# A two-layer gated block of attention and FFN on one core: key staging and two weight loads moved to GpSimd's queue, and a new hand-written order of steps on every engine

## Chip, cores and metric

The kernel runs on one core of a Trainium2 chip. The metric is device time in microseconds (us), the median of several executions. Lower is better.

## What is computed

The input x has 16 sequences of 128 tokens by 256 features; each has a context of 128 rows by 64. Two layers follow each other, each of them a cross-attention and an FFN with a residual that is scaled by the tanh of a gate:

```python
x = x + tanh(g_x[0]) * (softmax(q k^T / 4) v @ Wc.T + bc)        # q = layernorm(x), 16 heads of 16, 4 key groups, k = v = ctx
x = x + tanh(g_f[0]) * (keep2of4(silu(n @ w_gate) * (n @ w_up)) @ w_down)   # n = layernorm(x), inner size 1024
x = x + tanh(g_x[1]) * (softmax(q k^T / sqrt(8)) v)              # 32 heads of 8, 8 key groups, same ctx
x = x + tanh(g_f[1]) * (sum of the top 2 of 8 SwiGLU experts of 176, weighted, + one shared expert)
```

`keep2of4` keeps the two largest of each four inner values by their size. Matmuls of the first layer run in three products of high and low parts (hi x hi, hi x lo, lo x hi), those of the second in two.

## The kernel before, in words

**Units.** One unit is one layer of one sequence: L = 0 or 1, i = 0 to 15, so 32 units. Units 0 to 3 are layer 0 of sequences 0 to 3; then layer 1 of sequence i and layer 0 of sequence i + 4 alternate; units 28 to 31 are layer 1 of the last four sequences. Each unit has four halves: `attention_1` (norm, query transposes, QK products and their maxima), `attention_2` (scores, exponentials, PV, normalisation and projection), `ffn_1` (norm, up and gate products) and `ffn_2` (hidden activations transposed, down product, residual).

**Order.** Every engine runs the same generators. Where a generator yields, a step ends. The table `TIMES` holds, for each engine, layer and half, one number for each step; a step of unit n is sorted by `SLOT * n + number`, and `merge` writes the steps out in that order. The order on each engine is therefore fixed by the table; across engines only semaphores act. A few one-time parts (`one_hot_1`, `late_constants`, `load_w13`, `load_w2`, `prepare`, `round_keys`, `round_up`, `round_down`, `split_keys`, `split_up`, `split_down`) have one number each. The SP queue has no table: it issues in the order of its own loop.

**Start.** Keys come transposed (`kt_raw`), are rounded to a high part `kh` (it lies in down_hi until the down weights are there) and a low part `kl` (in down_lo). The first two sequences of layer 0 take their keys straight from these. For the others the keys are staged in DRAM: `kd0a` (two copies of the high part, shape 4 x 16 x 2048 each) and `kd0b` for layer 0, `kd1` (three copies, 8 x 8 x 2048 each) for layer 1. In the function `stage_keys` (L335 on) SP issues kd0a, kd0b, the down weights (L343) and the three kd1 copies (L345), and then waits for the first three. Behind that it loads x and the keys of sequence 3 and 2 and on: `load_x` L286, `load_k0` L306 and L308, `load_k1` L314.

**Places that the prediction's steps touch.** GpSimd (POOL): `load_w13` L564 waits for both up weights (`ld_up`) and then issues the 3168 KB of expert weights; L458 and L461 the two rstd operations of a norm; L473 the low part of the queries; L482 and L487 the residual with bias and the copy of the values. TensorE (PE): L751 all transposes; L790 QK; L819, L820 scores of layer 0 and L822 of layer 1; L833 PV; L743, L745, L746 the three products. ScalarE (ACT): L607 rounds the up weights, L659 the exponentials, L615 (in `round_down`) the down weights. VectorE (DVE): L1045 low part of the up weights, L1067 the normalised input, L1123 the residual of attention 0, L1169 which values to keep, L1265 the output y of layer 1 (`f_out`), for which the next `ffn_2` on PE waits.

In the result of `ffn_2` of layer 1, bank `DOWN[1]` holds the sum until y is made of it:

```python
wait_before(pe, "f_out", n)      # before the first transpose of the next unit's ffn_2
```

## Time and profile before

| what | value |
|---|---|
| median of 3 runs | 653.55 us (652.01 to 655.19) |
| span of the profiled execution | 650.6 us; the page gives no device time of its own for it, the three runs lie 1.4 to 4.6 us above the span |
| PE busy | 583.8 us (90%) |
| DVE busy | 471.9 us (73%) |
| ACT busy | 436.7 us (67%) |
| POOL busy | 238.4 us (37%) |
| DMA | 21.44 MB, mean 33 GB/s over the span, 169 and 334 GB/s in the first two of 40 slices |

The page divides the span into 40 slices of 16.3 us and gives for each the busy share of each engine, the granted TensorE clock and the DMA load. The timeline lists instructions in order of time with the idle time before them and what ended it; the table of windows sums the busy time of each engine in a stretch. A busy PE is modelled: matmuls are pipelined, and rows that overlap by their duration follow each other at the distance of their starts.

### The profile page before, as it was taken

To read this page: it belongs to the slowest core of one execution; us is meant where nothing else is said; L and a number is where in the kernel's file an instruction comes from. 1 tells how busy PE (TensorE), PEld (TensorE's weight loads), DVE (VectorE), ACT (ScalarE), POOL (GpSimd) and SP (SyncE) were. 2 spreads that over 40 slices of the span, in tenths; PEclk is the share of its full clock that TensorE was granted. 3 is DMA by queue.
4 is the path that set the end of the run, shared out by engine and by line. 5 is a ranking of instruction groups with operands and counts; after the bars stand their busy time and mean duration, and the time that the engine had idled before them with its cause. 6 is when DMAs were issued, how large, how long until landed. Compare 5 with 4: busy or idle time off the path is not lost.

```text
span 650.6 us, 10817 instructions
## 1 busy us (share of the span) xinstructions
PE 583.8 (90%) x3552; PEld 450.4 (69%) x3552; DVE 471.9 (73%) x1152; ACT 436.7 (67%) x812; POOL 238.4 (37%) x498
## 2 busy tenths in 40 slices
PE   2644788999999999999999999999999999999886
PEld 1222566777878777777878787777778786767675
DVE  5351878686969788796869697887969696966444
ACT  3251755677776877676777868776777778678952
POOL 4440435261534334251615343342515152341120
PEclk9965999999999999999999999999999999999999
DMA  5842006000000000000000000000000000000000
GB/s 169 334 152 74 8 17 109 18 10 17 15 22 9 22 14 20 8 18 17 18 19 16 19 9 22 14 19 9 19 8 11 8 11 10 10 8 2 10 8 17
DMA packets 24694, 21.44 MB, mean 33 GB/s; under 512 B 9872, under 2 KB 23680, under 8 KB 23744
## 3 DMA queue, kind: packets, MB, share of 16 engines
q1 hardware_dynamic: 22272, 15.14, 8.1%
q0 software_dynamic: 1888, 4.87, 2.5%
q10 hardware_dynamic: 480, 0.75, 0.5%
q8 instruction: 29, 0.48, 0.3%
q14 instruction: 25, 0.20, 0.1%
HBM read 12.61 MB, written 5.24 MB: 27 GB/s over the span
## 4 chain that ended last, share of the span: by engine, by line
PE 64%; ACT 13%; POOL 8%; DVE 7%; issue 7%; ACTq 0%; DVEq 0%; POOLq 0%
PE bank L743 12%; PE bank L751 12%; PE bank L746 11%; PE bank L790 7%; PE bank L833 7%; PE bank L745 5%; PE bank L822 4%; ACT L659 3%; POOL rt L549 3%; ACT pt L659 2%; ACT L697 2%; PE bank L819 2%; PE bank L820 2%; PE bank L912 1%; POOL a_rs L461 1%
## 5 line engine op out<-in xcount | busy, mean ns | idle before, releaser
L659 ACT ACTIVATE pt<-bank 128x512 f32<-128x512 f32 x192 | 109.3, 602 | 9.0 <-PE bank L822 5.5
L1093 DVE TENSOR_REDUCE mx<-bank 128x4 f32<-128x512 f32 x128 | 86.1, 684 | 8.3 <-PE bank L790 7.5
L708 ACT ACTIVATE ht_hi<-bank 128x512 fp32r<-128x512 f32 (+1 forms) x96 | 50.5, 543 | 61.4 <-PE bank L751 60.7
L743 PE MATMUL bank<-w_r,at_hi 128*128 128x352 f32 x256 | 88.3, 346 | 3.5 <-DVE work L1201 0.9
L458 POOL TENSOR_SCALAR a_ve<-a_mv 128x1 f32<-128x1 f32 x32 | 9.1, 284 | 216.0 <-DVE a_mv L1063 215.1
L746 PE MATMUL bank<-w_r,at_lo 128*128 128x352 f32 x256 | 82.2, 323 | 0.0
L1138 DVE SCALAR_TENSOR_TENSOR work<-bank,cw,work 128x176 f32<-128x176 f32 x128 | 45.3, 396 | 42.4 <-ACT work L725 28.4
L1232 DVE TENSOR_TENSOR ht_lo<-bank,ht_hi 128x512 fp32r<-128x512 f32 (+1 forms) x96 | 58.0, 618 | 18.4 <-ACT ht_hi L708 18.3
L1093 DVE TENSOR_REDUCE q0b<-bank 128x4 f32<-128x512 f32 x64 | 42.6, 688 | 36.6 <-PE bank L790 36.4
L822 PE MATMUL bank<-qt,k 128*128 128x512 f32 x128 | 54.1, 443 | 7.4 <-DMA qt<-mt 3.3
L743 PEld LDWEIGHTS bank<-w_r,at_hi 128*128 128x128 f32 x256 | 48.4, 189 | 15.4 <-DVE work L1201 5.8
L743 PE MATMUL bank<-up_hi,at_hi 128*128 128x512 f32 x128 | 55.5, 433 | 0.0
L751 PE MATMUL bank<-ident,work 128*128 128x128 f32 x336 | 50.5, 275 | 4.5 <-DVE work L1138 2.5
L790 PE MATMUL bank<-k,qt 128*128 128x512 f32 x128 | 49.6, 426 | 2.4 <-ACT qt L643 1.9
L745 PE MATMUL bank<-up_lo,at_hi 128*128 128x512 f32 x128 | 50.9, 397 | 0.0
L746 PE MATMUL bank<-up_hi,at_lo 128*128 128x512 f32 x128 | 50.7, 396 | 0.0
L743 PE MATMUL bank<-w_r,ht_hi 128*128 128x256 f32 x208 | 50.2, 281 | 0.0
L746 PE MATMUL bank<-w_r,ht_lo 128*128 128x256 f32 x208 | 49.9, 279 | 0.0
L833 PE MATMUL bank<-pt,v 128*32 128x512 f32 x384 | 49.6, 619 | 0.0
L746 PEld LDWEIGHTS bank<-w_r,at_lo 128*128 128x128 f32 x256 | 48.2, 188 | 1.9
L751 PEld LDWEIGHTS bank<-ident,work 128*128 128x128 f32 x336 | 40.2, 141 | 13.5 <-DVE work L1138 3.7
L517 POOL TENSOR_TENSOR work<-work,keep 128x512 f32<-128x512 f32 x32 | 37.3, 1166 | 25.0 <-DVE keep L1169 25.0
(163 smaller groups left out, 1540.0 us busy)
## 6 DMA issues: line engine op xcount, KB each, us to landing
w_r<-in_w POOLq DMA_DIRECT2D x1, 3168.0 KB, 11.1
x<-in_x SPq DMA_DIRECT2D x16, 128.0 KB, 2.1
work<-in_w_up SPq DMA_DIRECT2D x2, 1024.0 KB, 6.1
k<-kd SPq DMA_DIRECT2D x128, 12.0 KB
out<-y SPq DMA_DIRECT2D x16, 128.0 KB, 1.7
w_r<-in_w POOLq DMA_DIRECT2D x1, 1536.0 KB, 7.1
kd0a<-down_hi SPq DMA_DIRECT2D x2, 512.0 KB
pt<-in_w_down SPq DMA_DIRECT2D x1, 1024.0 KB, 22.4
```

The costliest lines, as they stand in the source:

```text
L659: act.activation(pt[:, g, :], PV[g % 2][:, :], ACT.Exp, scale=float(HD[L]) ** -0.5)\
L708: act.activation(ht_hi[:, 4 * t:4 * t + cols // P, :], DOWN[b][:, 0:cols].rearrange("p (k t) -> p k t", t=P), ACT.Copy)\
L743: pe.matmul(o, a_hi, w_hi, start=first, stop=False, skip_group_check=free)
L745: pe.matmul(o, a_hi, w_lo, start=False, stop=False, skip_group_check=free)
L746: return pe.matmul(o, a_lo, w_hi, start=False, stop=last, skip_group_check=free)
L751: last = pe.transpose(o[:, P * k:P * (k + 1)], src(k), ident[:, :])
L790: pe.matmul(QK[(1 + m) % 2][:, :], qt[b][:, t, P * j:P * (j + 1)], k_[:, 4 * t:4 * t + 4, :].rearrange("p g t -> p (g t)"), start=True, st ...
L822: last = pe.matmul(o, k1[c][:, g, :], qt[b][:, g // 4, :], start=True, stop=True)
L833: last = pe.matmul(PV[0][BLK * g:BLK * (g + 1), :], vv[:, 4 * t + g, :], pt[:, 4 * t + g, :], start=t == 0, stop=t == tiles - 1, skip_grou ...
L1093: dve.tensor_reduce(o, QK[(1 + m) % 2][:, :].rearrange("p (g t) -> p g t", t=T), AX.X, ALU.max, negate=True).then_inc(S["a_r"], step)
L1138: last = dve.scalar_tensor_tensor(out=hid[b][:, EI * e:EI * (e + 1)], in0=o[:, EI * k:EI * (k + 1)], scalar=cw[b][:, e:e + 1], in1=sg[b][: ...
L1232: dve.tensor_tensor(ht_lo[:, r, :], DOWN[b][:, 0:cols].rearrange("p (k t) -> p k t", t=P), ht_hi[:, r, :].bitcast(F32), ALU.subtract).then ...
```

## The change

SP no longer issues the three kd1 copies and the down weights. GpSimd does, in two new one-time parts, `stage_keys_1` and `load_down`. All tables are new; units 0 to 5 and 27 to 31 have own absolute numbers (`OWN`), which replace the slot number plus the table's. On TensorE the wait for the transposed FFN input now belongs to the step that uses it. GpSimd's wait at the end of `late_constants` is gone (PE and ACT wait for these constants themselves), and ACT's `round_down` now also waits for the layer 0 staging.

```diff
         TIMES = {
             "Pool": {
-                (0, 0): [-12726, -11933, -8176, 2795, 4595],
+                (0, 0): [-8434, -3962, -3935, 4667, 5504],
...
-                "load_w13": [61],
+                "stage_keys_1": [15650],
+                "load_down": [24817],
+                "load_w13": [33596],
...
+        OWN = {
+            "Pool": {
+                (0, 0): [-6372, -6371, -6370, -6038, 2225],
...
-                    steps += [(SLOT * n + t, n, h, run) for t in TIMES[name][h, L]]
+                    own = OWN[name].get((n, h))
+                    steps += [(t, n, h, run) for t in own or [SLOT * n + t for t in TIMES[name][h, L]]]
...
                 sp.dma_start(kd0b.rearrange("g d n -> (g d) n"), kl.bitcast(F32)).then_inc(S["scratch_k0"], 16)
-                sp.dma_start(down_raw, w_down.rearrange("(k p) n -> p k n", p=P)).then_inc(S["ld_down"], 16)
-                for a, part in enumerate((kh, kh, kl)):
-                    sp.dma_start(kd1[:, a], part.bitcast(F32)).then_inc(S["scratch_k1"], 16)
                 sp.wait_ge(S["scratch_k0"], 16 * 3)
...
-                pool.wait_ge(S["c_late"], 12)
                 yield
...
+            def stage_keys_1():
+                pool.wait_ge(S["c_kh"], 2)
+                pool.wait_ge(S["c_kl"], 2)
+                for a, part in enumerate((kh, kh, kl)):
+                    pool.dma_start(kd1[:, a], part.bitcast(F32)).then_inc(S["scratch_k1"], 16)
+                yield
+
+            def load_down():
+                pool.wait_ge(S["c_kl"], 2)
+                pool.dma_start(down_raw, w_down.rearrange("(k p) n -> p k n", p=P)).then_inc(S["ld_down"], 16)
+                yield
...
             def round_down():
+                act.wait_ge(S["scratch_k0"], 16 * 3)
                 act.wait_ge(S["scratch_k1"], 16 * 3)
...
                 turn(UP[0], lambda k: f_xn[:, P * k:P * (k + 1)], KT).then_inc(S["f_xt_ps"], 1)
-                yield
-                wait(pe, "f_at_hi", n)
-                wait(pe, "f_at_lo", n)
                 if L == 0:
                     for c in range(2):
                         yield
+                        if c == 0:
+                            wait(pe, "f_at_hi", n)
+                            wait(pe, "f_at_lo", n)
```

Three places show what the new numbers do to the order.

**GpSimd, in units 0 to 2.** In these rows q0a belongs to the queries, w_r<-in_w is the load of the expert weights, kd<-down_hi and kd<-down_lo the layer 1 staging, pt<-in_w_down the down weights. Before:

```order
L473 TENSOR_TENSOR q0a<-a_xn,q0a 128x16x16 [waits a_q_hi]
L564 DMA w_r<-in_w 128x2x3168 [waits ld_up]
L482 TENSOR_TENSOR xr<-x_0,bcg 128x256 [waits c_vec,ld_x0]
L487 COPY v_0<-ct 128x4x16 [waits ld_ct0]
L458 TENSOR_SCALAR a_ve<-a_mv 128x1 [waits a_mvd]
L461 TENSOR_TENSOR a_rs<-a_ve,neg_half 128x1 [waits a_veps]
L473 TENSOR_TENSOR q0a<-a_xn,q0a 128x16x16 [waits a_q_hi]
```

Now:

```order
L667 TENSOR_TENSOR xr<-x_1,bcg 128x256 [waits ld_x1]
L751 DMA kd<-down_hi 8x8x2048 [waits c_kl,c_kh]
L751 DMA kd<-down_hi 8x8x2048
L751 DMA kd<-down_lo 8x8x2048
L643 TENSOR_SCALAR a_ve<-a_mv 128x1 [waits a_mvd]
...
L658 TENSOR_TENSOR q0a<-a_xn,q0a 128x16x16 [waits a_q_hi]
L756 DMA pt<-in_w_down 128x8x256 [waits c_kl]
L761 DMA w_r<-in_w 128x2x3168 [waits ld_up]
L643 TENSOR_SCALAR f_ve<-f_mv 128x1 [waits f_mvd]
L646 TENSOR_TENSOR f_rs<-f_ve,neg_half 128x1 [waits f_veps]
```

The load of the expert weights went from behind unit 0's queries to behind unit 2's; the staging stands between unit 1's residual and unit 2's norm, and the two weight loads directly ahead of unit 0's FFN norm.

**TensorE, at unit 0's FFN and unit 2's QK.** The rows `k0a,qt` with a wait for ld_k00 are unit 2's QK, the rows with up_hi and up_lo unit 0's up and gate products. Before:

```order
L751 MATMUL bank<-ident,f_xn 128x128 [waits f_norm,c_lo,c_hi]
L751 MATMUL bank<-ident,f_xn 128x128
L790 MATMUL bank<-k0a,qt 128x512 [waits a_qt,ld_k00]
L790 MATMUL bank<-k0a,qt 128x512
L833 MATMUL bank<-pt,v_1 32x512 [waits a_e,v0_done]
L833 MATMUL bank<-pt,v_1 32x512 x3
L743 MATMUL bank<-up_hi,at_hi 128x512 [waits f_at_lo,f_at_hi]
```

Now:

```order
L949 MATMUL bank<-ident,f_xn 128x128 [waits f_norm,c_lo,c_hi]
L949 MATMUL bank<-ident,f_xn 128x128
L941 MATMUL bank<-up_hi,at_hi 128x512 [waits f_at_lo,f_at_hi]
...
L949 MATMUL bank<-ident,on 128x128 [waits a_on]
L949 MATMUL bank<-ident,on 128x128
L949 MATMUL bank<-ident,q0a 128x128 [waits a_q_lo,a_q_hi,a_r]
L949 MATMUL bank<-ident,q0a 128x128 x3
L941 MATMUL bank<-up_hi,at_hi 128x512 [waits f_sg0]
L943 MATMUL bank<-up_lo,at_hi 128x512
L944 MATMUL bank<-up_hi,at_lo 128x512
L988 MATMUL bank<-k0a,qt 128x512 [waits a_qt,ld_k00]
```

Fifteen up and gate matmuls of unit 0 (twelve in the gap of the rows and at its upper edge, three at its end) and unit 1's PV now stand ahead of unit 2's QK, where before none of the fifteen did.

**VectorE, in the middle of the kernel, around the output y of a layer 1 unit.** keep and both belong to the layer 0 unit behind it. Before:

```order
L1169 TENSOR_TENSOR keep<-lead,lose 128x512 [waits f_lead0]
L1265 SCALAR_TENSOR_TENSOR y<-bank,tg,xr 128x256 [waits st_y,f_y]
L1060 BN_STATS f_stat<-xr 128x6 [waits a_out]
L1063 BN_AGGR f_mv<-f_stat 128x2 [waits f_stats]
L1154 TENSOR_TENSOR lose<-work 128x2x128 [waits f_abs1,f_keep0]
L1157 TENSOR_TENSOR pmax<-work 128x256
L1158 TENSOR_TENSOR pmin<-work 128x256
L1067 TENSOR_SCALAR f_xn<-xr,f_mv,f_rs 128x256 [waits f_rstd]
```

Now:

```order
L1354 TENSOR_TENSOR lose<-work 128x2x128 [waits f_abs1,f_keep0]
L1267 TENSOR_SCALAR f_xn<-xr,f_mv,f_rs 128x256 [waits f_rstd]
L1357 TENSOR_TENSOR pmax<-work 128x256
L1358 TENSOR_TENSOR pmin<-work 128x256
L1362 TENSOR_TENSOR both<-pmin,pmax 128x128 [waits f_pairs1]
L1363 TENSOR_TENSOR both<-pmin,pmax 128x128
L1293 TENSOR_REDUCE mx<-bank 128x4 [waits a_m]
L1465 SCALAR_TENSOR_TENSOR y<-bank,tg,xr 128x256 [waits st_y,f_y]
L1369 TENSOR_TENSOR keep<-lead,lose 128x512 [waits f_lead1]
```

y moved behind the norm, the comparisons and one of the next unit's maxima. On TensorE the last down matmul of the layer 1 unit now stands six rows ahead of the transpose that waits for y (two score matmuls, one QK, two transposes between them), where before twelve rows with eight query transposes, six score matmuls and two QK stood there. Counted over the whole kernel, the places at which TensorE goes from a run of transposes to another kind of matmul fell from 208 to 160, in a pair of units in the middle from 13 to 9.

## Rows read from the trace of the kernel before

**Rows 1.** The page, section 2: busy tenths of PE and granted clock, 40 slices.

```profile
PE   2644788999999999999999999999999999999886
PEclk9965999999999999999999999999999999999999
```

**Rows 2.** Windows: us; busy (count) of PE, PEld, DVE, ACT, POOL; clock, DMA share, GB/s.

```profile
0.00:38.00 38.00, 17.31 (x54) 9.02 (x55) 17.58 (x35) 14.89 (x23) 15.76 (x44) 1.00 0.69 237
38.00:62.00 24.00, 9.39 (x28) 4.37 (x27) 7.72 (x9) 5.06 (x9) 6.53 (x5) 0.50 0.35 116
62.00:140.00 78.00, 67.92 (x394) 50.93 (x393) 61.38 (x137) 48.52 (x84) 33.35 (x62) 0.98 0.19 33
140.00:540.00 400.00, 392.56 (x2480) 311.39 (x2479) 317.57 (x794) 293.89 (x558) 156.44 (x328) 1.00 0.05 15
540.00:600.00 60.00, 56.10 (x348) 42.21 (x349) 43.55 (x112) 45.86 (x87) 18.55 (x42) 1.00 0.03 8
600.00:650.60 50.60, 40.47 (x258) 32.47 (x257) 24.07 (x70) 28.48 (x53) 7.78 (x18) 1.00 0.04 12
```

**Rows 3.** Timeline, 42 to 63 us: PE at unit 2's QK and unit 0's FFN.

```profile
44.72 0.66 PE L751 MATMUL bank<-ident,f_xn 128*128 128x128 f32 x2 [1.79 <-DVE f_xn L1067]
57.42 1.19 PE L790 MATMUL bank<-k0a,qt 128*128 128x512 f32 x2 [12.04 <-issue]
...
60.40 0.80 PE L743 MATMUL bank<-up_hi,at_hi 128*128 128x512 f32 x1
61.00 0.63 PE L745 MATMUL bank<-up_lo,at_hi 128*128 128x512 f32 x1
61.42 0.63 PE L746 MATMUL bank<-up_hi,at_lo 128*128 128x512 f32 x1
...
62.17 0.39 PE L743 MATMUL bank<-up_hi,at_hi 128*128 128x512 f32 x1
62.40 0.40 PE L745 MATMUL bank<-up_lo,at_hi 128*128 128x512 f32 x1
```

**Rows 4.** Timeline of SP's DMA queue, 22 to 55 us: time in the queue's issue.

```profile
22.37 1.26 SPq L340 DMA_DIRECT2D kd0a<-down_hi  x2
25.66 17.25 SPq L345 DMA_DIRECT2D kd<-down_hi  x2
54.44 0.42 SPq L308 DMA_DIRECT2D k0b<-kd0b  x1
```

**Rows 5.** The tile kd, 0 to 62 us: min/median/max ns, first and last start.

```profile
L345 SPq DMA_DIRECT2D kd<-down_hi x2: 2322/8602/14883, 25.7 to 40.6; - x2
```

**Rows 6.** Windows of 22 to 40 us, columns as in rows 2.

```profile
22.00:32.00 10.00, 7.96 (x24) 3.52 (x24) 4.58 (x6) 4.08 (x8) 5.38 (x15) 1.00 1.04 406
34.00:40.00 6.00, 4.02 (x16) 2.35 (x16) 3.85 (x7) 5.31 (x7) 2.74 (x3) 0.84 0.25 98
```

**Rows 7.** Timeline, 19 to 43 us: POOL, PE and DVE at the start.

```profile
19.20 0.98 POOL L564 DMA_DIRECT2D w_r<-in_w  x1 [9.90 <-DMA work<-in_w_up]
23.53 0.79 PE L819 MATMUL bank<-qt,k0a 128*128 128x512 f32 x1 [3.95 <-ACT pt L659]
34.91 0.48 DVE L1123 SCALAR_TENSOR_TENSOR xr<-bank,tg,xr 128x256 f32<-128x256 f32 x1 [1.08 <-PE bank L746]
38.00 4.99 DVE L1045 TENSOR_TENSOR up_lo<-work,up_hi 128x2048 fp32r<-128x2048 f32 x2
```

**Rows 8.** Timeline of PE in the middle: a run of transposes, then down products.

```profile
318.69 0.36 PE L743 MATMUL bank<-down_hi,ht_hi 128*128 128x256 f32 x1
318.89 0.28 PE L745 MATMUL bank<-down_lo,ht_hi 128*128 128x256 f32 x1
319.00 0.28 PE L746 MATMUL bank<-down_hi,ht_lo 128*128 128x256 f32 x1
```

**Rows 9.** Timeline of 311 to 315 us: y, and PE's transpose that waits for it.

```profile
311.48 0.48 DVE L1265 SCALAR_TENSOR_TENSOR y<-bank,tg,xr 128x256 f32<-128x256 f32 x1 [0.24 <-PE bank L746]
314.66 0.63 PE L751 MATMUL bank<-ident,work 128*128 128x128 f32 x4
```

More of the change, by code:

```diff
@@ L203, in flamingo_block @@
-                "load_w13": [61],
-                "load_w2": [80360],
+                (0, 0): [-8434, -3962, -3935, 4667, 5504],
+                (0, 1): [-16381, -16380, -16379, -3320],
+                (1, 0): [23064],
+                (1, 1): [-11340],
+                (2, 0): [36332, 38587, 47291, 52752, 55415],
+                (2, 1): [33873, 34310, 40177, 40178, 40398, 42369, 43752, 43772, 43773],
+                (3, 0): [57898, 59834, 60068],
+                (3, 1): [42284],
+                "one_hot_1": [-13658],
@@ L211, in flamingo_block @@
-                (2, 0): [48564, 54697, 56775, 59277, 61858],
-                (2, 1): [49748, 54795, 55454, 56580, 58664, 59330],
-                (3, 0): [60865, 74180, 75237],
-                (3, 1): [59488, 61027, 74290, 75390, 75654, 75655, 78503],
-                "prepare": [2709],
-                "round_keys": [5972],
-                "round_up": [38364],
-                "round_down": [56819],
+                (0, 0): [540, 4888, 5686],
+                (0, 1): [-1598, -1091, 3805, 5504],
@@ new lines, in flamingo_block @@
+                (1, 0): [7314, 19508, 22499, 28332, 28427, 28428, 34625, 36690],
+                (1, 1): [12599, 19317, 23049, 23635, 28030, 28031, 30267, 32142, 32143, 33243, 34866, 35339],
+                (2, 0): [45385, 54544, 55104, 60187, 63183],
+                (2, 1): [53144, 56591, 56592, 56749, 57564, 59554],
+                (3, 0): [70151, 74283, 75391],
+                (3, 1): [59960, 61281, 74343, 75042, 75314, 76890, 80244],
+                "prepare": [6505],
+                "round_keys": [13727],
@@ L573, in load_w2 @@
                 yield
-            merge("Pool", (attention_1, attention_2, ffn_1, ffn_2), (one_hot_1, late_constants, load_w13, load_w2))
+            merge("Pool", (attention_1, attention_2, ffn_1, ffn_2), (one_hot_1, late_constants, stage_keys_1, load_down, load_w13, load_w2))
         @block.scalar
@@ L903, in ffn_1 @@
                     yield
+                    wait(pe, "f_at_hi", n)
+                    wait(pe, "f_at_lo", n)
                     c0 = 2 * E * EI
```

75 lines of the change are left out of this document (58 added, 17 removed), and 165 rows, old and new, of tables (OWN, TIMES).

## Prediction, on record before the changed kernel was run

> **What bounds the kernel now.** I read the slices first, then the windows, then the timeline of the start queue by queue. The slices [rows 1] show three kernels in one: a start in which PE is busy 2 to 7 tenths of the time and its granted clock falls to 0.5, a long middle at 9, and an end at 8. The windows put numbers to it [rows 2]. PE sits idle 20.7 us of the first 38, 14.6 of the next 24 (at a granted clock of 0.50, the 1.2 GHz level), 10.1 of 78 up to 140 us, only 7.4 of the 400 us of the middle, 3.9 of 60 and then 10.1 of the last 50.6. So the middle is bounded by TensorE's own work, and a change can win much only at the start, something at the end, and in the middle only by making PE's stream shorter.
>
> At the start two things hold PE. First, GpSimd waits 9.90 us for the up weights only to issue the load of the expert weights [rows 7]. Unit 1's norm stands behind that; ACT's exponentials of unit 0 stand behind unit 1's queries, and PE shows 3.95 us of idle time for them [rows 7]. Second, and larger: PE transposes unit 0's FFN input at 44.72, and then stands 12.04 us until unit 2's QK can start at 57.42 [rows 3]. The page calls it "issue", but the wait is on that unit's keys: SP issues the last of their loads at 54.44 [rows 4]. SP was late since its queue took 17.25 us to take two kd1 copies [rows 4], of which the first was held 14.9 us, until the second started at 40.6 [rows 5]. The windows say why [rows 6]: from 22 to 32 us the DMA engines are full (share 1.04, 406 GB/s), from 34 to 40 they carry 98 GB/s at a share of 0.25, so four of 16 engines still work on something while twelve rest. That fits kd0a, whose shape has four groups.
>
> **The change, part by part.**
>
> *GpSimd's wait.* load_w13 moves behind unit 2's queries, when the up weights have long landed. The 9.90 us go. PE gets of it what its chain got: the 3.95 us ahead of the score matmul [rows 7], and about 0.5 us of queueing behind it. Unit 0's attention residual, at 34.91 before [rows 7], comes at about 30.5. What is late next is the low part of the up weights on DVE (4.99 us, 38.00 to 42.99 before [rows 7]); it moves up by some 7 us since it no longer stands behind unit 2's norm, and ends near 36. Unit 0's FFN norm now stands behind it: about 2.3 us for its five small operations.
>
> *Two weight loads ahead of that norm.* GpSimd issues the down and expert weights right before the FFN's rstd. The one such issue in the trace took 0.98 us [rows 7]; I take 2 us for both. So unit 0's FFN input is transposed at about 40.5 instead of 44.72, and its first product can start near 41.5. These bytes now come after the keys' staging. Per engine they are some 5 us of traffic at the pace of the full window, and their users (the down weights some 10 us later, the expert weights in unit 4's FFN) are late enough, so I cost them at nothing more.
>
> *The staging.* SP is free for kd0a when the first keys are issued and no longer waits for unit 0's residual and values: near 20.5 instead of 22.37 [rows 4]. The drain of kd0a took from 22.37 to 40.6 [rows 4, 5], 18.2 us, beside the expert weights: 3168 KB over 16 engines, 198 KB each. Now kd1 runs beside it in their place: 1536 KB in eight groups, 192 KB each on eight engines. I take the same 18.2 us, so kd0a is down near 38.7. The lower bound, if kd1 came onto other engines, is 1 MB at 98 GB/s [rows 6], 10.7 us, and an end at 31; the upper bound is that nothing gets faster. Behind it SP issues x, ct and eight key loads, ten at 0.42 us and a small gap, 4.6 us; before, the last issue at 54.44 plus 0.42 was followed by the QK 2.6 us later [rows 3, 4]. Keys of unit 2: 38.7 + 4.6 + 2.6 = 45.9 us.
>
> The Trainium skill speaks against this part: "DMA: Bandwidth & Descriptors", section "Issuing engines are not separate DMA queues", says that DMAs of several issuing engines run on the same 16 engines, and that a second issuer saves only issue time, usually small beside the transfer. Here the trace shows issue time that isn't small, 17.25 us [rows 4], because SP's queue was full. By the rule alone the sum would be that of the first rival below.
>
> *PE's order.* Twelve up and gate matmuls, two groups of transposes and three more matmuls now come before unit 2's QK. At the slow level such matmuls follow each other at 0.42 us, at the fast one at 0.23 [rows 3]. After a pause they start slow: 12 x 0.42 is 5.0 us, with transposes some 6, so PE reaches the QK near 47 us, a little after the keys. Both ends agree, and PE ends the two QK near 48. Before, the same work (fifteen up matmuls included) was done at about 60.40 plus 15 matmuls at 0.23 to 0.42, near 64.5. **Start: -16.5 us.** Bounds: -10 (GpSimd held longer, clock slow throughout) and -21.
>
> *62 to 140 us.* 10.1 us of idle [rows 2]; units 2 to 5 have own numbers. Nothing in the rows says that a given stall goes; I take -2, bounds +2 and -6.
>
> *The middle.* Each time PE goes from transposes to other matmuls, the first one takes longer: 318.69 to 318.89 is 0.20, the next distance 0.11 [rows 8], so 0.09 us. The new order has 48 such places fewer (160 for 208): 48 x 0.09 = 4.3 us, over all 32 units. **-4.3 us.** The 7.4 us of idle in the middle [rows 2] bound what waits could give back; a new wait is a rival. The FFN wait on PE that is now part of the next step stands at the same place, and costs nothing.
>
> *The end.* 14.0 us of idle in the last 110 [rows 2]. The last unit's chain can't be filled by anything; units 27 to 31 have own numbers. I take -3, bounds +2 and -7.
>
> *The waits added or taken away* on GpSimd (c_late) and ACT (scratch_k0) cost nothing: the first is on memsets done by then, the second lands before the down weights, for which ACT waits in any case.
>
> **Sum.** -16.5 - 2 - 4.3 - 3 = -25.8 us on a span of 650.6: 624.8. The median of the runs, 653.55, lies 3.0 above the span, so 627.8; I say **628 us**.
>
> **The rivals.**
>
> 1. *Issue is not what counts.* kd1 and kd0a fill the same engines, and the keys of unit 2 come as late as before, near 57. Then the start wins only the fifteen matmuls done meanwhile (3.5 us at 0.23) and what little of GpSimd's wait shows. With the other terms: 650.6 - 3.5 - 9.3 + 3 = 641. For: the engines were full from 22 to 32 us [rows 6]. Against: from 34 to 40 twelve rested, and the second kd1 issue began only at 40.6 [rows 5], so keys queued behind it. Chance 0.10.
>
> 2. *GpSimd is held as SP was.* If its own queue fills, the 14.9 us [rows 5] fall on it at unit 1 and perhaps again ahead of the FFN's rstd. Unit 0's FFN would start near 50 to 53 instead of 41.5: about 10 us of the start's gain are lost, 638. Against: the expert weights, twice as much as kd1, took it 0.98 us [rows 7]. Chance 0.12.
>
> 3. *Slower than before: y comes late in the middle.* Before, y was made at 311.48 and PE's transpose that waits for it came at 314.66, 3.2 us later [rows 9]. Now only two score matmuls, one QK and two transposes, 0.9 us, stand between the last down matmul and that transpose, and on DVE y stands behind norm, four comparisons and a maximum of 0.3 to 0.7 us each, 2.5 us. If DVE gets to these only when the sum is ready, 2.5 + 0.5 for y less 0.9 is 2.1 us per pair, twelve times 25: all gains are gone, 653. From 2.2 us per pair on, if the maximum's QK comes late as well, it is slower: 2.6 us would give 659. For: DVE is busy 79% of the middle [rows 2]. Against: these steps don't depend on y, and DVE can do them while PE runs 26 down matmuls. Chance 0.05. Another 0.03 goes to smaller losses of this kind that leave it within 0.5%.
>
> 4. *The orders do less.* Start as forecast, but middle and end change nothing since other waits take their place: 650.6 - 16.5 + 3 = 637. Chance 0.2.
>
> The forecast's case, with its own bounds, has 0.5.
>
> **The numbers.** The likeliest case gives 628. Its unknown costs reach down to about 614 (start -21, 62 to 140 -6, end -7, middle -6) and cases 1, 2 and 4 up to 641. Range 614 to 642: outside are the slower case, the cases of hardly any gain, and tails of the others. A measurement of this kernel can tell about 0.5% (3.3 us) from no change: faster by more 0.92, within 0.03, slower 0.05.
>
> **What would show it.** SP issues kd0a near 20.5 us and has unit 2's key loads out by 44; no DMA issue on SP is held for more than some 2 us. GpSimd shows no wait of 9.90 us, and its four new issues take about 1 us each. PE's 12.04 us before unit 2's QK are gone or under 3, with the QK near 47. The windows up to 62 us show some 16 us less idle than before. In the middle a pair of units takes 0.3 to 0.4 us less than now, and PE's transpose after y waits under 0.3 us. Wrong it would be if the keys land after 52, if GpSimd's issues take more than 5 us, or if PE shows a wait on y of 1 us or more in each pair.

## The result, and the profile after

The changed kernel takes **647.54 us** (median of 7 runs, 646.15 to 650.89) against 653.55 us for the kernel before, run beside it (7 runs, 650.78 to 655.66): a ratio of 0.9913, 95% interval 0.9884 to 0.9942. That is faster, by 6.0 us or 0.9%, and clear of the noise. The forecast said 628, with a range of 614 to 642. The sign was right, the size was four times too large, and the measured time lies above the range.

The slices of the changed kernel, to be laid beside [rows 1]:

```profile
PE   2674898999999999999999999999999999999896
PEclk9957999999999999999999999999999999999999
```

Its windows (columns as in [rows 2]):

```profile
0.00:38.00 38.00, 18.43 (x57) 10.76 (x58) 23.06 (x34) 15.66 (x25) 16.34 (x46) 0.90 0.64 160
38.00:62.00 24.00, 12.78 (x41) 7.83 (x41) 4.40 (x14) 5.81 (x10) 5.11 (x9) 0.64 0.66 235
62.00:140.00 78.00, 71.19 (x416) 53.33 (x415) 65.76 (x146) 50.25 (x88) 38.94 (x69) 0.98 0.19 35
140.00:540.00 400.00, 384.10 (x2459) 310.68 (x2459) 314.38 (x794) 291.04 (x557) 160.58 (x324) 1.00 0.05 15
540.00:600.00 60.00, 56.88 (x358) 43.86 (x357) 45.30 (x114) 46.36 (x89) 17.16 (x38) 1.00 0.03 10
600.00:644.00 44.00, 35.31 (x230) 28.41 (x228) 19.47 (x55) 24.76 (x46) 6.71 (x16) 1.00 0.03 10
```

PE's idle time up to 62 us went from 35.3 to 30.8 us (38 - 18.43 and 24 - 12.78): 4.5 us less, not 16. From 62 to 140 us it went from 10.1 to 6.8, in the last stretch (540 us to the end) from 14.0 to 11.8. In the middle it **doubled**, from 7.4 to 15.9 us. These add up to only 1.5 us less idle time; the other 5.1 of the 6.6 us by which the span shrank are busy time of PE, 583.8 us before and 578.7 now. So the start gained little, the middle gave back in waits what a shorter stream of PE had won, and what is left is small.

PE at unit 0's FFN and unit 2's QK, against [rows 3]:

```profile
45.79 0.77 PE L941 MATMUL bank<-up_hi,at_hi 128*128 128x512 f32 x1 [1.02 <-DVE at_lo L1383]
...
52.21 0.39 PE L944 MATMUL bank<-up_hi,at_lo 128*128 128x512 f32 x1
61.25 1.19 PE L988 MATMUL bank<-k0a,qt 128*128 128x512 f32 x2 [8.65 <-DMA k0b<-kd0b]
```

The fifteen up and gate matmuls now come ahead of the QK, as the order says, and are through at 52.6. But the QK then stands 8.65 us for its keys and starts at 61.25, 3.8 us **later** than before (57.42). SP's queue and GpSimd's, against [rows 4] and [rows 7]:

```profile
21.02 4.20 SPq L529 DMA_DIRECT2D kd0a<-down_hi  x2
25.26 2.08 SPq L531 DMA_DIRECT2D kd0b<-down_lo  x1
49.71 0.34 SPq L475 DMA_DIRECT2D x<-in_x  x1
...
54.93 0.42 SPq L497 DMA_DIRECT2D k0b<-kd0b  x1
```

```profile
20.05 1.43 POOL L751 DMA_DIRECT2D kd<-down_hi  x2
21.46 0.55 POOL L751 DMA_DIRECT2D kd<-down_lo  x1
...
38.79 1.03 POOL L756 DMA_DIRECT2D pt<-in_w_down  x1
39.83 0.73 POOL L761 DMA_DIRECT2D w_r<-in_w  x1
```

SP isn't held by issues any more: kd0a and kd0b are out by 27.3. Yet x, the load behind SP's wait for them, is issued at 49.71, since kd0a and kd0b have landed only then: 28.7 us after kd0a's issue, where the forecast took 18.2. The windows of the stretch, with the DMA share and GB/s last:

```profile
34.00:38.00 4.00, 3.31 (x9) 2.10 (x10) 4.00 (x2) 1.57 (x4) 0.00 (x0) 0.50 0.30 80
38.00:42.00 4.00, 3.16 (x12) 0.90 (x11) 1.42 (x6) 1.67 (x3) 3.90 (x6) 0.50 0.40 129
42.00:46.00 4.00, 2.27 (x11) 1.38 (x8) 1.07 (x4) 1.78 (x4) 0.42 (x2) 0.50 1.03 374
46.00:50.00 4.00, 4.00 (x10) 3.14 (x11) 0.27 (x1) 1.39 (x2) 0.00 (x0) 0.50 1.08 426
```

From 34 to 38 us a tail of about five engines' worth drains at 80 GB/s; then w_down and w13 fill all engines while it still isn't done. The window of 22 to 32 us belongs beside the first of [rows 6]. There the engines were as full and carried 406 GB/s, here 174:

```profile
22.00:32.00 10.00, 5.76 (x26) 3.10 (x26) 5.27 (x9) 6.37 (x7) 3.53 (x16) 0.93 1.00 174
```

The table of waits of PE over the whole run (us in total, times, longest) has new lines for the middle, and the timeline shows the first of them:

```profile
PE bank L949 <- DVE y L1465: 6.6, 10, 0.7
PE bank L941 <- DVE ht_lo L1432: 6.0, 15, 0.6
PE bank L988 <- ACT qt L841: 4.5, 11, 0.6
```

```profile
308.66 0.68 DVE L1293 TENSOR_REDUCE mx<-bank 128x4 f32<-128x512 f32 x1
309.26 0.47 DVE L1465 SCALAR_TENSOR_TENSOR y<-bank,tg,xr 128x256 f32<-128x256 f32 x1
```

y stands on DVE behind a maximum of 0.68 us, and PE's transpose, which came 3.2 us after y before [rows 9], waits 0.7 us for it in most pairs. Between 140 and 540 us, the three lines come to 15.4 us (6.6, 5.2 and 3.6); before, all of PE's waits that the table names there came to 3.4. Nine pairs of units took 322.70 us before (y at 203.93 and 526.63), 35.86 each; now 324.77 (200.85 to 525.62), 36.09 each. The forecast had 0.3 to 0.4 us less. The windows from y to y hold the same nine pairs and show both sides, before and now:

```profile
203.93:526.63 322.70, 317.20 (x1999) 251.07 (x1998) 255.52 (x639) 237.25 (x451) 125.27 (x262) 1.00 0.05 15
200.85:525.62 324.77, 311.44 (x1998) 252.55 (x1998) 255.05 (x640) 235.02 (x451) 129.92 (x260) 1.00 0.05 15
```

PE is busy 5.8 us less and idle 7.8 us more.

### The profile page after: what moved, and what is told of

It reads as the page before. It is cut to its first block, busy times and chain, and to the rows that moved or that the text cites. A ratio compares the mean times of both kernels' runs of the same rounds, so it can differ in the third digit from the quotient of the medians.

```text
span 644.0 us, 10817 instructions
## 1 busy us (share of the span) xinstructions
PE 578.7 (90%) x3552; PEld 454.9 (71%) x3552; DVE 472.4 (73%) x1152; ACT 433.9 (67%) x812; POOL 244.8 (38%) x502
## 4 chain that ended last, share of the span: by engine, by line
PE 64%; DVE 14%; ACT 8%; DMA 5%; SPq 4%; issue 3%; POOL 1%; DVEq 0%; ACTq 0%; POOLq 0%
PE bank L941 14%; PE bank L944 13%; PE bank L949 10%; PE bank L1031 7%; PE bank L988 6%; PE bank L943 6%; PE bank L1020 4%; DMA kd0b<-down_lo 4%; ACT L857 2%; DVE mx L1293 2%; ACT pt L857 2%; SPq L488 1%; DVE ht_lo L1432 1%; DVE pmin L1358 1%; PE bank L1112 1%
## 5 line engine op out<-in xcount | busy, mean ns | idle before, releaser
L949 PEld LDWEIGHTS bank<-ident,work 128*128 128x128 f32 x336 | 38.3, 141 | 20.2 <-issue 11.0
L643 POOL TENSOR_SCALAR a_ve<-a_mv 128x1 f32<-128x1 f32 x32 | 7.7, 240 | 117.9 <-DVE a_mv L1263 116.8
L941 PE MATMUL bank<-w_r,ht_hi 128*128 128x256 f32 x208 | 52.2, 286 | 0.0
L1020 PE MATMUL bank<-qt,k 128*128 128x512 f32 x128 | 46.2, 415 | 0.8 <-DMA qt<-mt 0.5
```

What stands on the lines that cost most here:

```text
L941: pe.matmul(o, a_hi, w_hi, start=first, stop=False, skip_group_check=free)
L949: last = pe.transpose(o[:, P * k:P * (k + 1)], src(k), ident[:, :])
L1020: last = pe.matmul(o, k1[c][:, g, :], qt[b][:, g // 4, :], start=True, stop=True)
```

## The experiments

Times are medians; the ratio is to the kernel before on the same chip, with its 95% interval. That kernel took 652.2 to 654.2 us in the five sets. The changed kernel is called "the change" below. w13 are the expert weights (3168 KB), w_down the down weights; wc products are the projection at the end of an attention, ao_lo the low part of their input, f_xn the normalised input of an FFN, up_lo the low part of the up weights, a_rs the rstd of an attention's norm.

### Whose queue: staging back on SP, loads that wait

**1. Staging and w_down back on SP** (w13 still late, all orders new).

```diff
+                sp.dma_start(down_raw, w_down...)            # in SP's stage_keys, as before
+                sp.dma_start(kd1[:, a], part...)             # three times
-            merge("Pool", ..., stage_keys_1, load_down, load_w13, load_w2))
+            merge("Pool", ..., load_w13, load_w2))
```

> The changed kernel with one part undone: the three kd1 copies and the down weights are issued by SP again, where they stood before; the new order of steps and the late load of the expert weights stay. Theory A (the keys of unit 2 came late because kd1 runs beside kd0a, and the two weight loads beside their tail; who issues is second): without the expert weights beside it kd0a drains sooner, but SP is held by kd1 again; keys of unit 2 at 52 to 58 us, total within 3 us of the changed kernel's 647.5. Theory B (taking the issue off SP is what gave the 6 us): keys later than 61 us, total about 653.

646.94 us, ratio 0.9886 (0.9842 to 0.993): no measurable difference from the change (0.9913). SP had unit 2's key loads out by 47.1, 8 us earlier than the change, and still the QK started at 61.67. The tile k0b shows the time from issue to landing, and the timeline PE's wait:

```profile
DMA to landing us min/median/max: 3.6/6.4/14.9
```

```profile
61.67 1.19 PE L991 MATMUL bank<-k0a,qt 128*128 128x512 f32 x2 [13.70 <-DMA k0b<-kd0b]
```

The same loads took 1.6 to 4.0 us in the kernel before. Keys issued early came late all the same, with w13's 3168 KB under way. Theory A had the total right, but the keys too early (52 to 58 us).

**2. w_down and w13 issued only when kd0a and kd0b have landed. 3. The same, and kd1 too.**

```diff
             def load_down():
                 pool.wait_ge(S["c_kl"], 2)
+                pool.wait_ge(S["scratch_k0"], 16 * 3)        # 2 and 3; numbers behind v of unit 0
             def stage_keys_1():
+                pool.wait_ge(S["scratch_k0"], 16 * 3)        # 3 alone
```

> The changed kernel, but GpSimd issues the down and expert weights only when kd0a and kd0b have landed (behind unit 2's values, where it had nothing to do for 17.8 us). Theory A: the tail of kd0a and kd0b no longer shares its engines, so SP's wait ends near 46 instead of 49.7 and the key loads aren't slowed; keys of unit 2 near 53 to 55 instead of 61, total 5 to 7 us lower, 641 to 643. Rival (kd0a's tail is bound by itself): no change, 647.

> As the one before, and kd1 as well is issued only after kd0a and kd0b have landed. Theory A: kd0a drains alone in about 11 us from 21, SP's wait ends at 33 to 35, keys of unit 2 near 41, before TensorE asks for them; the start is then bound by unit 0's FFN input, whose first product stood at 45.8; total 10 to 14 us lower, 634 to 638. Rival (staging is slow by itself, whatever runs beside it): SP's wait still ends after 42, total no more than 3 us below the second kernel.

648.39 us (0.9913, 0.9879 to 0.9947) and 645.90 us (0.9872, 0.9837 to 0.9908). What they give is the landing of kd0a and kd0b, read at SP's next issue: 46.26 us with kd1 beside them, and with nothing beside them:

```profile
38.98 0.33 SPq L475 DMA_DIRECT2D x<-in_x  x1
```

```profile
34.00:36.00 2.00, 1.31 (x5) 0.82 (x4) 2.00 (x2) 0.60 (x1) 0.00 (x0) 0.50 0.26 106
```

So 18 us are what kd0a, with kd0b behind it, takes **alone**, from 28 us on at a share near 0.26, four engines of 16. kd1 on the other queue adds 7 us, the weight loads 3.5 more (49.71). Neither run gained what theory A had (641 to 643 and 634 to 638), since the loads that had waited then ran beside unit 2's keys (landing in up to 12.3 us in run 3).

**4. Everything behind unit 2's keys**: kd1, w_down and w13 wait for `ld_k0[0]` to show them.

> The kernel after the change, but GpSimd issues the copies of kd1 and the loads of w_down and w13 only when unit 2's keys have landed. Theory A (unit 2's keys come late for two reasons: kd0a's copies take 18 us by themselves, as in the run where all three waited for them, where they ended at 39.0 us, and the key loads behind them then take 10 us instead of 2 because the weight loads run beside them): kd0a done at 39, keys loaded by 43, the key products of unit 2 no longer wait for keys, start by 52 to 54 instead of 61.2, time 6 to 8 us below the changed kernel's (640 to 642). Rival B (the products start near 60 whatever the keys do, since in three kernels with other queues they always did, so another wait stands behind this one): keys by 43 all the same, the products wait on something else until 58 or later, time 645 to 648.

644.66 us (0.9878, 0.9844 to 0.9912). The wait on keys is gone and the QK starts at 53.02 instead of 61.25, as theory A said; the total missed its 640 to 642. The next wait took most of the gain: the scores of unit 2 stood 6.63 us for a copy on ACT, behind its rounding of w_down, whose own wait (7.45 us) was named as one on unit 3's last keys. Both had something: the keys were the wait, and another one stood close behind.

### The parts of the change alone, on the kernel before

**5. w13 late, alone. 6. kd1 and w_down on GpSimd's queue, alone.**

```diff
-                "load_w13": [61],
+                "load_w13": [31825],                         # 5: behind q0a of unit 2
```

```diff
-                sp.dma_start(kd1[:, a], part...)             # 6: and w_down; GpSimd issues them
+                "stage_keys_1": [24994],
+                "load_down": [24995],
```

> The kernel before, with only the load of w13 moved behind q0a of unit 2 on GpSimd, as the change does (no other order, no staging moved). My prediction's reason (GpSimd's 9.9 us wait ahead of this issue is felt by TensorE as 3.95 us before the first scores): 3 to 4 us less, 649 to 651. Rival (the late load runs beside the key loads of unit 2 and makes them land later, as it seems to in the changed kernel): the wait on the keys grows by as much, 653 to 656.

> The kernel before, with only kd1's copies and w_down's load moved from SP's queue to GpSimd's, behind v of unit 1 (no other order, w13 early as before). My prediction's reason (SP held 17.25 us by them is what makes the keys late): SP free by 30 to 39, keys of unit 2 by 45, 6 to 10 us less, 643 to 648. Theory now (kd0a's own copies, four engines wide and slowed by kd1's beside them, end at 40 to 47 whoever issues kd1): gain 2 to 5 us, 648 to 652, and SP waits for scratch_k0 until 40 or later.

658.74 us (1.0078, 1.0049 to 1.0107) and 659.28 us (1.0090, 1.0055 to 1.0125). **Each makes the kernel before 5 us slower.** In 5, PE's first wc product came at 27.67 instead of 33.93, and then all of it was lost and more: key loads took up to 17.3 us to land, and QK began at 62.84.

```profile
DMA to landing us min/median/max: 2.4/5.6/17.3
```

In 6, SP's next issue behind kd0a came at 56.37, neither at 30 to 39, as the prediction's reason had it, nor at 40 to 47, as my newer one did, and both had expected a gain; in the kernel before it came at 44.8, held by issues.

```profile
56.37 0.33 SPq L288 DMA_DIRECT2D x<-in_x  x1
```

The reading that fits these runs: on one queue kd1 stands **behind** kd0a and leaves its four engines alone; on two, both are served at once, and kd0a, which nobody can do without, gets only a part. The Trainium skill has this rule in "DMA: Bandwidth & Descriptors", section "Queues, rings and completion order": each DMA engine goes round the queues that have work for it. Runs 3, 2 and 6 agree with it (39.0, 46.3, 56.4 us); how the shares fall was not measured, and run 6 moves kd1 and w_down together, so it does not tell one from the other.

**7. The orders alone**: the change with staging on SP and w13 early, as before.

```diff
-                "load_w13": [33596],                         # from run 1
+                "load_w13": [61],
```

> The change's step orders alone: staging and w_down on SP as before, and w13 issued early at before's place in GpSimd's order. If late w13 costs in this order what it costs in the old one (5 us, from the runs on the kernel before): 640 to 643, better than the whole change. If the early issue's hold of GpSimd (9.9 us of waiting for w_up) costs the start as much as it gives the keys: 645 to 648.

**641.55 us** (0.9810, 0.9769 to 0.9851): 11.8 us gained, twice what the whole change gains. Staging's issue holds SP for 17.72 us as before, GpSimd waits 7.68 us for w_up, PE stands 5.78 us ahead of unit 0's scores; and all the same unit 2's QK starts without a wait on keys, since unit 0's FFN, which now stands ahead of it, ends only then:

```profile
58.06 0.70 PE L991 MATMUL bank<-k0a,qt 128*128 128x512 f32 x2
```

Run 1 is this kernel with w13 late, 5.4 us slower, the same price as in run 5 (5.1). The change is run 1 with staging on GpSimd, 0.6 slower, within the uncertainty. So: orders -11.8, late w13 +5.4, staging +0.6, together -5.8, the 6 us that the change gains. These are differences of medians of different sets, each good to some 2.5 us; by the ratios they are -12.4, +5.0 and +1.8.

### Where kd0a's 18 us come from

**8. kd0a as eight copies of 16 rows**, in the change; **9. the same in the kernel before**, and nothing else.

```diff
                 for a in range(2):
-                    sp.dma_start(kd0a[:, a], kh.bitcast(F32)).then_inc(S["scratch_k0"], 16)
+                    for g in range(G0):
+                        sp.dma_start(kd0a[g, a], kh[HD0 * g:HD0 * (g + 1), :].bitcast(F32)).then_inc(S["scratch_k0"], 16)
```

> The kernel after the change, but each copy of kd0a is issued as four copies of 16 rows of 8 KB, one for each group, instead of one copy with four groups outermost. Theory A (a copy is spread over as many of the 16 DMA engines as its outermost dimension has steps: with nothing but kd0a under way the share stood at 0.26 and 106 GB/s, about four engines of 16): the eight copies end by 30 to 33 us instead of 49.7, x and the key loads of unit 2 follow before the weight loads are issued at 39, the 8.6 us wait on the keys is gone, products at 51 to 53, time 639 to 642. Rival (the 106 GB/s is the rate of this SBUF to DRAM path with its 8 KB rows, not of four engines): copies still end at 45 or later, time as after, 646 to 648.

> The kernel before, with only kd0a's two copies as eight copies of 16 rows. Theory A (kd0a's spread over four engines is what made unit 2's keys late in the kernel before too, where SP was held 17 us by kd1's issues behind it): kd1's copies still have eight groups outermost and SP still issues them, so SP is held less, 4 to 8 us instead of 17, keys of unit 2 land by 45, the 12 us wait on them falls to under 5: 646 to 650. If SP's own issue of the kd1 copies is what held it, whatever kd0a does: SP held 12 us or more, time within 2 us of before, 652 to 655.

642.21 us (0.9838, 0.9801 to 0.9875) and 646.42 us (0.9912, 0.9878 to 0.9946). **On the kernel before, this edit of one loop gains as much as the whole change.** There unit 2's key loads begin at 41.15 instead of 48.22, and QK's wait falls from 12.04 to 4.93 us; from 24 to 32 us, with w13 beside the copies, the engines carried 414 GB/s at a share of 1.05. In the change, beside kd1, the eight copies held SP for 14.46 us and landed at 40.28, not by 33 as theory A had it, with the engines at 176 GB/s from 24 to 40 us; QK still waits 3.37 us for keys and starts at 55.44:

```profile
21.01 14.46 SPq L530 DMA_DIRECT2D kd0a<-down_hi  x8
35.51 0.52 SPq L533 DMA_DIRECT2D kd0b<-down_lo  x1
40.28 0.35 SPq L475 DMA_DIRECT2D x<-in_x  x1
```

That an outermost dimension of fewer than 16 steps, 4 in kd0a's shape, confines a DMA to at most as many engines is stated by the Trainium skill, "DMA: Bandwidth & Descriptors", section "Rules for kernel authors"; the share of 0.26 in run 3 agrees.

**10. y's number before the first maximum**, in the change; **11. with 8 and 10 together**.

```diff
-                (3, 1): [58216, 59267, 62031, 66061, 69539, 72658, 74148, 76997, 83187],
+                (3, 1): [58216, 59267, 62031, 66061, 69539, 72658, 74148, 76997, 82110],
```

> The changed kernel with one number moved: y of a layer 1 unit stands ahead of the next unit's first maximum on VectorE, instead of behind it. Theory (the wait on y, 6.6 us in ten pairs, is lost time of TensorE's stream): that wait falls under 1 us, total 4 to 6 us lower, about 642. Rival (TensorE's stream in the middle is held by the next wait, on the maximum or on ht_lo): total within 2 us of 647.5.

> Both: kd0a as eight copies of 16 rows, and y's last addition of layer 1 ahead of the next unit's first maximum on VectorE. If the two losses are separate places (A): the gains add, 6 to 8 us and 4.4 us below the changed kernel, 634 to 638. If the middle absorbs what the start gives (B: a pacing engine other than TensorE there): no better than 640.

643.12 us (0.9827, 0.9792 to 0.9863) and 637.46 us (0.9759, 0.9717 to 0.9800). One number in a table is worth about 4.4 us (medians of two sets); in run 10 the wait on y falls from 6.6 us to 0.4 in the stretch of the middle, and nine pairs take 321.35 us, 35.71 each, 3.4 us less than in the change. So of the 0.7 us that each pair waits, the time shows 0.4. With both, the gains of 8 and 10 add (-5.3 and -4.4, together -10.1). The profile of 11 has a loss of its own, which that of 8 lacks: VectorE got unit 2's x only at 31.2, and PE stood 6.1 us for unit 1's maxima behind that. Runs 2 and 10, where kd1 is also issued at 20 us, show it too (30.7, 29.8); the change, 8, and all runs with a later kd1 don't have it. The traces show how little decides it: SP issues this x at 20.0 us in all five. Where kd1's first copy is issued at 19.6 (2, 10, 11), x lands in 9.7 to 11.2 us, where it is issued at 19.8 or 20.05 (8, the change), in 2.3.

```profile
31.22 0.43 DVE L1262 BATCH_NORM_STATS2 a_stat<-x 128x6 f32<-128x256 f32 x1 [12.85 <-DMA x<-in_x]
```

**12. kd1 only when kd0a and kd0b have landed**, added to 11.

```diff
-                "stage_keys_1": [15650],
+                "stage_keys_1": [22833],
             def stage_keys_1():
+                pool.wait_ge(S["scratch_k0"], 16 * (2 * G0 + 1))
```

> The kernel with kd0a as eight copies and y moved, and in addition GpSimd issues kd1's copies only when kd0a and kd0b have landed (about 10 us later). Theory A (two sets of copies that read the same 64 partitions share one rate: with both under way the engines stood at a share of 1.0 and only 142 to 196 GB/s, while kd0a beside w13 in the changed copy of the kernel before gave 400 GB/s; and x of unit 2, issued at the same time as kd1, lands late behind them, at 31.2 us in that run): SP is held under 5 us by kd0a instead of 14.5, kd0a has landed by 33 instead of 40.3, x of unit 2 lands by 26, no 6 us wait of TensorE on q0b before 32 us, time 2 to 5 us below that kernel's, 632 to 636. Rival (the rate belongs to each copy out of SBUF, kd1 or not): kd0a still ends at 38 or later, time 636 to 639.

635.14 us (0.9719, 0.9679 to 0.9759). SP is held 4.5 us, all has landed at 30.33, and x comes at 22.2:

```profile
30.33 0.35 SPq L475 DMA_DIRECT2D x<-in_x  x1
```

```profile
22.23 0.43 DVE L1263 BATCH_NORM_STATS2 a_stat<-x 128x6 f32<-128x256 f32 x1 [3.86 <-DMA x<-in_x]
```

```profile
21.00:30.00 9.00, 5.14 (x25) 2.43 (x23) 4.63 (x8) 4.98 (x8) 3.19 (x14) 0.95 0.91 193
```

The last row sharpens the theory: also with almost nothing beside them, these copies fill the engines to a share of 0.91 at only 193 GB/s. So it isn't the second set of copies that brings the rate down. Copies out of these 64 partitions went at about this rate with or without it, and in run 8 kd0a had to share it with kd1 (176 GB/s for all traffic). Why the rate is this one, no run tells.

### Keys first, and a wait in the wrong place

**13. Unit 2's norm later on VectorE**, added to 12. **14. Keys first**: kd1 waits for unit 2's keys, w_down and w13 for unit 3's. **15. 14 with the norm later. 16. As 15, but w13 at 20 us.**

```diff
-                (2, 0): [25383, 26697, 29508, 49556, 49557, 52394, 52395],
+                (2, 0): [30725, 30726, 33470, 49556, 49557, 52394, 52395],     # 13, 15, 16: VectorE; in 15 and 16 GpSimd's part too
```

```diff
             def stage_keys_1():
+                pool.wait_ge(ld_k0[0], 16 * 20)              # 14 to 16
             def load_down():
+                pool.wait_ge(ld_k0[1], 16 * 20)              # 14 to 16, number 41600; w13 behind it in 14 and 15
```

> The last kernel, and on VectorE the norm of unit 2 (statistics, mean, normalising) moved behind ao_lo and xr of unit 0, where it stood ahead of them and normalising took 2.03 us beside GpSimd's memset. If the wait of 3.4 us before the first wc product of unit 0 is for ao_lo behind that normalising (A): the wait falls to about 1, up_lo starts 2 us earlier, the first FFN product by 44 instead of 45.8, 1 to 2 us less than the last kernel. If the clock and the other engines set this stretch (B): same within 0.5 us.

> From the kernel in which kd1 follows kd0a: kd1's copies now wait for the landing of unit 2's keys, and the loads of w_down and w13 for unit 3's. Theory (what runs on another queue at the same time takes its share from the keys, what waits does not): SP issues unit 2's eight key loads from 31.2 in 3.5 us instead of 13, landed by 37; TensorE's wait of 4.85 us on them is gone, unit 3's keys land by 52, no wait on keys at all, time 3 to 5 us less than that kernel's, 630 to 632. Rival (another wait takes its place, w_down or w13 arriving late for ACT's rounding before its copy of qt, as in the run where all loads followed the keys): 633 to 636.

> The same, and unit 2's norm on VectorE behind ao_lo and xr of unit 0, with GpSimd's share of it behind its memsets, so that they no longer run beside up_lo (in the run that moved only VectorE's part two selections on GpSimd took 2.3 us each instead of 0.3 and f_xn came 3.2 us late). The first FFN product comes 2 to 3 us earlier, at 41 to 42 instead of 43.7, and nothing gives it back: 1.5 to 2.5 us less than the kernel beside it. If this stretch is given back at a later wait: equal within 0.5.

> The kernel with keys first and norm later, but w13 issued at 20 us beside kd0a's eight copies, not after the keys. Theory: 3.2 MB beside 1.5 MB at 400 GB/s take 12 us, kd0a lands at 31 to 33 instead of 30, unit 2's keys by 39, still ahead of their product at 49 to 51; x of unit 2 lands up to 5 us later, which the later norm can bear to 28 us: equal to the kernel beside it within 1 us, or up to 3 us slower if x comes after 28.

636.76 (0.9740, 0.9699 to 0.9780), 638.29 (0.9766, 0.9729 to 0.9804), 638.96 (0.9773, 0.9741 to 0.9804) and 642.40 us (0.9823, 0.9790 to 0.9855): none better than 12. In 13 the wait before the first wc product did fall, from 3.34 to 0.98 us, but GpSimd's memsets slid beside up_lo, two selections took 2.3 us each instead of 0.3, kd1 and f_xn came behind them, and PE stood 3.19 us for f_xn. In 14 unit 2's keys land in 1.6 to 1.7 us and nobody on PE waits for them; my own wait on GpSimd stood ahead of unit 3's norm instead, and VectorE, and PE behind it, stood for that:

```profile
52.70 1.02 POOL L760 DMA_DIRECT2D pt<-in_w_down  x1 [11.79 <-DMA k0b<-kd0b]
```

The second pair of unit 2's QK:

```profile
57.27 1.36 PE L992 MATMUL bank<-k0a,qt 128*128 128x512 f32 x2 [7.65 <-DVE q0b L1297]
```

15 has the same wait; 16 tells w13 early (3.4 us slower than 15: kd0a landed at 35.0 instead of 30.5, and all behind it moved).

**17. Keys first, the waits behind a_rs of unit 3**: 12 with kd1 behind unit 2's keys and w13 alone behind unit 3's. **18. The same with the norm later**, GpSimd's part of it behind its memsets.

```diff
-                "load_w13": [33596],
+                "load_w13": [42649],
             def load_w13():
+                pool.wait_ge(ld_k0[1], 16 * 20)
```

> From the kernel in which kd1 follows kd0a: kd1's copies wait for the landing of unit 2's keys, w_down is issued behind them as there (38 us), and only w13 waits for unit 3's keys, behind a_rs of unit 3 on GpSimd, not ahead of it as in the run that was slower because GpSimd stood 11.8 us in that wait and VectorE's norm of unit 3 waited 7.6 us for it. Theory (keys ahead of all other transfers, and nobody behind the waits): the 4.85 us wait on unit 2's keys and the 7.65 us behind GpSimd's are both gone, key products of unit 2 at 48 to 49, time 3 to 5 us under the kernel with kd1 second: 630 to 632. Rival (ACT's rounding of w_down, or w13, comes late instead): 634 to 637.

> The same with unit 2's norm later on VectorE and GpSimd. The first FFN product at 42.5 instead of 43.7 and nothing behind it waits: 1 to 1.5 us less than the kernel beside it, 629 to 631. If the early stretch is given back by a later wait, as it was in the run on the kernel with kd1 second (+1.6 us): 632 to 634.

**633.25 us** (0.9683, 0.9651 to 0.9714) and **632.93 us** (0.9683, 0.9651 to 0.9714): 21 us faster than the kernel before and some 14 faster than the change, by one loop, two waits and a few numbers. Run 17 lies between its theory (630 to 632) and its rival (634 to 637), run 18 where the early stretch is given back (632 to 634). PE has no wait on the first layer's keys left in the first 140 us. But of the 4.85 us that waited for keys in 12, the medians show 1.9, which their intervals don't separate, and the traces next to nothing (spans 632.0 and 631.8). Unit 0's FFN and QK now follow each other without a gap, and yet QK of unit 2 starts only 0.2 us earlier than in 12 (52.98):

```profile
52.78 0.70 PE L992 MATMUL bank<-k0a,qt 128*128 128x512 f32 x2
```

The windows of 12 and 17 say where the wait went:

```profile
38.00:54.00 16.00, 8.58 (x41) 5.54 (x41) 4.17 (x12) 5.97 (x10) 4.51 (x9) 0.93 1.13 309
38.00:54.00 16.00, 13.34 (x44) 8.14 (x43) 4.73 (x15) 6.31 (x11) 4.57 (x9) 0.58 0.83 182
```

For much the same matmuls (41 and 44), PE was busy for 8.6 us at a granted clock of 0.93 in 12, with the wait beside them, and for 13.3 us at 0.58 in 17: the slower clock fills the place of the wait. Why the clock differs was not tested, and each figure is that of one profiled execution. In 18 the QK starts at 50.12, but the time is the same: 17 and 18 can't be told apart. In 18, PE then waits 1.50 and 1.25 us at unit 2's scores and runs at 0.57 from 58 to 66 us, where 17 has 1.00.

## Why the prediction was wrong

**What bounds the kernel: right.** The middle is TensorE's own, the start is what can be won: the best kernel's 21 us come mostly from there (in run 17's trace nine pairs take 321.44 us, only 1.3 less than before). "Four of 16 engines still work on kd0a" was right too, and the most valuable sentence of the text: but it was used only to explain the hold, not asked as a question, why four?

**The staging and the late weight loads: the step that failed.** It took kd0a's 18.2 us as untouched by kd1 beside it, since the bytes per engine (192 for 198 KB) were the same as w13's. It then let the loads of w_down and w13 run "at nothing more". Measured: 18 us alone, 25 beside kd1, 28.7 with the weight loads; and key loads that landed in 1.6 to 4.0 us in the kernel before took 2.0 to 6.2 in the change and up to 17.3 in run 5. Keys of unit 2 came at 61 instead of 45.9. Moving the staging was worth nothing measurable (0.6 us the wrong way), and the late w13, forecast as a gain of some 4 us ahead of the score matmuls and no cost, made the kernel 5.4 us slower on balance (run 1 against run 7). The error was one of accounting, twice. The same bytes per engine are not the same time: from 22 to 32 us full engines carried 406 GB/s while w13 ran beside kd0a [rows 6], and 174 while kd1 did. And what had to be asked was what is served ahead of what. In these runs the one queue kept an order that the second gave up. By that reading SP's 17.25 us of hold [rows 4], which looked like a loss, were in part kd0a's protection. Run 6 shows that without the new orders this part alone makes it slower.

**Rival 1 had the mechanism** (the same engines, keys as late as before), was given 0.10, and its 641 was 6 us short as well: it still counted 3.5 us for matmuls moved forward and 9.3 for the other terms. Against it the text put that kd1's second issue began only at 40.6, so keys queued behind it. That was true, and beside the point. The rule beside it, in the Trainium skill's "DMA: Bandwidth & Descriptors", section "Issuing engines are not separate DMA queues", says that a second issuer saves only the time to issue, usually small beside the transfer. Run 1 against the change agrees in the time, which differs by 0.6 us, though SP's hold did fall from 12.26 us in run 1 to 4.20.

**GpSimd's wait: half right.** The 9.90 us went and its issues took 0.55 to 1.43 us (1.43 for a pair), so rival 2 is out. But unit 0's residual came at 33.37, not 30.5, and the first FFN product at 45.79, not 41.5. The new order on VectorE puts unit 2's normalising, 2.03 us long beside GpSimd's memsets, ahead of ao_lo. Moved behind it together with GpSimd's part, it brings the product 1.3 to 2.0 us forward (run 15: 42.49 against 43.74 in 14; run 18: 43.74 against 45.69 in 17); moved on VectorE alone it doesn't (run 13: 44.09 against 43.73 in 12). The rest of the 4.3 us is open. So keys in time would not have given the QK at 47 either: in run 4, where nothing waits for them, it starts at 53.02. From the first product to there it takes 7.2 us, where the forecast had 5.5 and left out the three matmuls behind the transposes.

**62 to 140 us and the end: right in size, as far as idle time tells.** Idle time fell by 3.3 us (forecast 2) and by 2.2 (forecast 3).

**The middle: one of two terms missing.** Forecast -4.3 for fewer changes from transposes to products. PE's busy time of 140 to 540 us is 98.1% of the time before and, in run 10, 389.29 us, 97.3%: per pair 35.19 and 34.75 us, 0.44 less, which fits the term (four places fewer in a pair at 0.09 us each are 0.36), though no run isolates it. What was left out are the waits: y (0.7 a pair), and ht_lo and qt (0.4 for each wait), which were not on the list; what the last two cost in time no run tests. The third rival named the y mechanism and put its price at 2.1 us a pair and its chance at 0.05. Measured, PE waits 0.7 us a pair and the pair gets 0.4 us shorter without it (run 10). It was no rival but a term.

## What to carry to other kernels

Before moving a DMA to another queue, write down what the old queue served ahead of what: the transfer that somebody waits for must be alone, or first, and large loads that nobody needs yet should wait on **its** landing, from a place on their engine behind which nobody else stands. Where engines stand idle beside a transfer that is waited for, look at its shape first: the spread of one copy was worth as much as this whole rearrangement. And take a change of orders apart from a change of transfers: here the first gained 12 us and the late load of w13 hid nearly half of it. Last, a wait taken away ahead of a stretch is not yet time gained: look at the granted clock and at the next wait behind it.

## What the runs showed of the hardware

- A load of 8 to 16 KB lands in 1.6 us with the DMA engines free, and in up to 17.3 us with 3 MB of weights under way on another queue (runs 14 and 5).
- Copies from 64 partitions of SBUF to DRAM, nearly alone and spread over all engines, ran at 193 GB/s with a share of 0.91, and on four engines at 106 GB/s with 0.26 (run 3); with loads into SBUF beside them the engines carried 414 GB/s at 1.05 (runs 12 and 9). What limits the first is open.
- Issuing can hold the issuer while data flows: 4.5 us for eight copies with nothing beside them, 14.46 us with kd1's copies on the other queue, but 3.85 us beside the load of w13 there (runs 12, 8 and 9).
- VectorE's normalising of 128 x 256 took 2.03 us beside memsets of GpSimd (the change) and 0.40 without (run 15), and GpSimd's selections 2.3 us each beside up_lo instead of 0.3 (run 13), while up_lo kept its length (4.51 us, 4.48 in run 12). Either engine can be the one that is slowed.
- The granted clock of a stretch can take back what a wait gave: the same products before unit 2's QK ran at 0.93 with a wait of 4.85 us and at 0.58 without it, and the QK started at 52.98 and 52.78 (runs 12 and 17).
